# Group 2's normalised rows split and transposed by DMA instead of by TensorE, with a new order of work on every engine

## The chip, the cores and the metric

One Trainium2 chip, all eight cores. Each core runs the same program on one of the eight sequences of the batch, and no core talks to another. The time is device time of the slowest core in microseconds. Engines are named as the profile names them: PE (TensorE, matmuls and transposes, writes PSUM), PEld (its weight loads), DVE (VectorE), ACT (ScalarE), POOL (GpSimd, which does not read PSUM here), SP (SyncE, which only issues DMAs in this kernel).

## The reference

Per sequence (1024 rows of width 256), an attention-like layer with a residual and layer norm, then a gated feed-forward layer with a residual and layer norm:

```python
qkv = rms_norm(x) @ w_qkv.T;  q, k, v = split(qkv)
w = exp(rms_norm(k));  y = sigmoid(rms_norm(q)) * cumsum(w * v) / (cumsum(w) + 1e-6)
u, g = split(y @ w_swiglu.T)
x = layernorm(x + (x + (u * silu(g)) @ w_out.T))
h = silu(x @ w_gate.T / 127) * (x @ w_up.T / 127)          # 768 hidden columns
x = layernorm(x + (x + h @ w_down.T / 127))
```

## The kernel before

The 1024 rows are cut into four groups (0 to 3, `NG`) of 256 rows, two tiles of 128 rows each. Every group goes through the same stages, and the stages of different groups are interleaved on each engine:

- QK and V products on PE (`stage_qk` per tile, `stage_v` per group), squares, tanh and exp on ACT, `kv` on DVE.
- Transposes of exp(k), kv and tanh(q) on PE (`stage_t_w`, `stage_t_kv`, `stage_t_q`), cumulative sums, reciprocal and numerator on DVE, the product `y` on POOL.
- B: y times the gate and up halves of w_swiglu (`stage_b_first`, `stage_b_gate`, `stage_b_up`), silu on ACT, product p on DVE. C: p times w_out (`stage_c`), residual and statistics on DVE, the small powers on POOL, layer norm on ACT, which leaves the normalised rows x1 in `x_in`.
- X: x1 is transposed to x1T (`stage_x`, four 128x128 fp32 transposes per group into a PSUM bank). D: x1T times gate and up weights, in three slices k of 256 hidden columns per group (`stage_d_gate(k)`, `stage_d_up(k)`, k = 3g, 3g+1, 3g+2). E: h times w_down (`stage_e_high(k)`, `stage_e_low(k)`), second residual and layer norm, store.

Precision is kept by splitting fp32 operands into a high fp16 part and a low fp16 part (`_h` and `_l`, `hi` and `lo`). ACT makes the high part as a copy, DVE or POOL the low part as a subtraction. For x1T that is `x1T_hi_part` (ACT reads the PSUM bank) and `x1T_lo_part` (DVE reads the bank and the high part). Stage D waits for both.

There is no scheduler. Each engine's program is a list of calls written out by hand, and an engine runs its list strictly in that order; semaphores join the lists. The PSUM bank of each stage comes from tables at the top (`X1_BANKS` and so on), and the bare `pe.wait_ge` lines between calls on PE keep a bank from being overwritten before its reader is done. `H_LO_POOL` and `H_LO_DVE` say which engine makes the low part of h for slice k. SP's list is the loads, then the stores of the output; POOL's queue carries the gate, up and down weights.

At the start the first 256 rows are transposed by PE (`first_xT_part`), split by ACT (`first_xT_hi_part`) and DVE (`first_xT_lo_part`), and the weights of q and k, in two chunks of 128 input columns, are split by ACT (`qk_hi_part(c)`) and DVE (`qk_lo_part(c)`); `first_qk(t, c)` multiplies tile t with chunk c.

Of the kernel before, what the change touches and what calls it, by code (L numbers as in the profile page):

```python
# [5 lines left out]
FP16 = mybir.dt.float16  # L6
# [6 lines left out]
P = 128  # L13
# [17 lines left out]
WS = 256.0  # L31
DEQ = 1.0 / 127.0
# [6 lines left out]
XT_BANKS = (0, 1)  # L39
QK_BANKS = (0, 1, 3, 5, 0, 2, 6, 5)  # L40
V_BANKS = (2, 1, 1, 7)
W_BANKS = (4, 3, 2, 3)
KV_BANKS = (1, 1, 1, 7)
TQ_BANKS = (4, 3, 0, 1)
G_BANKS = (4, 3, 5, 3)
U_BANKS = (7, 6, 0, 7)
O_BANKS = (3, 5, 6, 0)
X1_BANKS = (6, 3, 2, 3)
GATE_BANKS = (2, 5, 4, 5, 5, 0, 2, 2, 0, 1, 0, 7)
UP_BANKS = (0, 2, 6, 0, 1, 1, 0, 1, 2, 7, 2, 2)  # L50
F_BANKS = (2, 3, 3)
LAST_F_BANKS = (2, 7)

F_CLOSED_HIGH, F_CLOSED_LOW = (), (2, 5, 7)


H_LO_POOL = [1, 0, 3, 4, 8, 9, 10, 11]
H_LO_DVE = [2, 5, 7, 6]


def post_ln_layer_kernel(nc, x, x_t, w_qkv_t, w_swiglu_t, w_out_t, w_gate_t, w_up_t, w_down_t, out):
# [7 lines left out]
    with ctx:  # L69
# [60 lines left out]
        nmr1 = sb("nmr1", [P, NT])  # L130
        x1T_h = sb("x1T_h", [P, NG, KC, GT], FP16)
# [64 lines left out]
        x1T_filled, x1T_hi, x1T_lo = sem("x1T_filled"), sem("x1T_hi"), sem("x1T_lo")  # L196
# [27 lines left out]
        def _(sp):  # L224
# [31 lines left out]
            load_out_weights()  # L256

# [10 lines left out]
        def _(pe):  # L268
# [134 lines left out]

            def stage_x(g):

                pe.wait_ge(x1_ready, g + 1)
                transposed(X1_BANKS[g], x_in[:, g * TT:(g + 1) * TT], x1T_filled)

            def stage_d(k, w, bank, filled):

                g, jp = k // JP, k % JP
                pe.wait_ge(x1T_hi, g + 1)
                for i in range(2):
# [4 lines left out]
                    pe.wait_ge(x1T_lo, g + 1)  # L418
# [134 lines left out]
            pe.wait_ge(ssqk_ready, 8)  # L553
            stage_c(1)
            pe.wait_ge(cumw_done, 6)
            stage_d_gate(0)
            pe.wait_ge(num_ready, 3)
            stage_d_up(0)
            pe.wait_ge(s1_ready, 2)
            stage_d_gate(1)  # L560
            pe.wait_ge(silgate_ready, 1)
            stage_d_up(1)
            stage_d_up(2)
            stage_d_gate(2)
            pe.wait_ge(silgate_ready, 2)
            pe.wait_ge(h_ready, 1)
            stage_b_first(2)
            pe.wait_ge(h_ready, 2)
# [763 lines left out]
```

## Time and profile before

| | |
|---|---|
| Median of 2 runs | 88.11 us (87.81 to 88.41) |
| The profiled execution, whole | 87.93 us |
| Its span on the slowest core (core 3) | 86.0 us |
| PE busy | 76.9 us (89%), 612 matmuls |
| DVE, ACT, POOL busy | 64.1, 54.5, 52.5 us |

```profile
## 2 busy tenths in 40 slices
PE   4996999999989989979999999999999999999200
PEld 1441556666668787968889888899888998889100
DVE  1017928999996999999999996769794919538820
ACT  5137599999988979842099354539864796650500
POOL 5104598789997977275398338872954503766900
PEclk9999999999999999999999999999999999999995
```

The page cuts the span into 40 slices of 2.15 us; each digit is the busy share of a slice in tenths. A wait for several semaphores is put down to the one that came last. A matmul's record is longer than the time until the next one can start, since matmuls overlap; the distance between starts is what a matmul costs PE.

### The profile page before, as it was taken

To read this page: it belongs to the slowest core of one execution; us is meant where nothing else is said; L and a number is where in the kernel's file an instruction comes from. 1 tells how busy PE (TensorE), PEld (TensorE's weight loads), DVE (VectorE), ACT (ScalarE), POOL (GpSimd) and SP (SyncE) were. 2 spreads that over 40 slices of the span, in tenths; PEclk is the share of its full clock that TensorE was granted. 3 is DMA by queue.
4 is the path that set the end of the run, shared out by engine and by line. 5 is a ranking of instruction groups with operands and counts; after the bars stand their busy time and mean duration, and the time that the engine had idled before them with its cause. 6 is when DMAs were issued, how large, how long until landed. Compare 5 with 4: busy or idle time off the path is not lost.

```text
span 85.8 us, 1769 instructions; the slowest of 8 cores (84.7 to 86.0 us)
## 1 busy us (share of the span) xinstructions
PE 76.5 (89%) x612; PEld 60.4 (70%) x612; DVE 64.2 (75%) x118; ACT 54.6 (64%) x130; POOL 53.0 (62%) x87
## 2 busy tenths in 40 slices
PE   4977999999989989979999999999999999999300
PEld 1431546666668787968899988899888988889200
DVE  1018928999996999999999996668894928638820
ACT  5146689999988979852099354629864796650400
POOL 5105698689997977375398438882955502776900
PEclk9999999999999999999999999999999999999985
DMA  1889997760049000002940000000012003000053
GB/s 23 159 209 243 337 358 249 86 111 0 0 45 136 10 4 4 8 0 20 107 56 0 0 8 0 0 0 0 0 51 79 0 0 122 0 8 0 0 176 69
DMA packets 5464, 5.74 MB, mean 67 GB/s; under 512 B 336, under 2 KB 4944, under 8 KB 5456
## 3 DMA queue, kind: packets, MB, share of 16 engines
q1 hardware_dynamic: 3984, 4.33, 17.5%
q0 software_dynamic: 1328, 1.18, 11.3%
q10 hardware_dynamic: 144, 0.13, 0.5%
q8 instruction: 5, 0.08, 0.4%
q14 instruction: 3, 0.02, 0.1%
HBM read 5.77 MB, written 1.05 MB: 79 GB/s over the span
## 4 chain that ended last, share of the span: by engine, by line
PE 48%; POOL 22%; ACT 8%; issue 6%; DMA 5%; DVE 4%; SPq 1%; POOLq 1%; ACTq 0%
PE ps L417 12%; PE ps L420 12%; PE ps L447 9%; POOL rqk L1191 5%; DMA qkv_st<-w_qkv_t 5%; POOL y L1198 4%; PE ps L362 3%; POOL y_l L1202 3%; POOL p_l L1206 3%; PE ps L357 3%; PE ps L356 3%; ACT junk_x L678 2%; PE ps L401 2%; POOL rx L1181 2%; PE ps L334 2%
## 5 line engine op out<-in xcount | busy, mean ns | idle before, releaser
L928 DVE RECIPROCAL rec<-cum_w 128x256 f32<-128x256 f32 x8 | 13.9, 1734 | 0.0
L1210 POOL TENSOR_TENSOR h_l<-h,h_h 128x512 f16<-128x512 f32 x8 | 9.5, 1201 | 5.4 <-ACT h_h L741 5.4
L979 DVE SCALAR_TENSOR_TENSOR h<-ps,h 128x512 f32<-128x512 f32 x12 | 7.9, 670 | 3.7 <-ACT h L737 1.9
L737 ACT ACTIVATE h<-ps 128x512 f32<-128x512 f32 x12 | 7.0, 592 | 5.1 <-PE ps L420 5.0
L1198 POOL TENSOR_TENSOR y<-y,rec 128x256 f32<-128x256 f32 x8 | 6.7, 842 | 4.7 <-DVE y L934 3.1
L741 ACT CAST h_h<-h 128x512 f16<-128x512 f32 x12 | 7.3, 615 | 3.5 <-DVE h L979 3.5
L417 PE MATMUL ps<-x1T_h,up_w 128*128 128x256 f16 x48 | 9.2, 273 | 0.0
L417 PE MATMUL ps<-x1T_h,gate_w 128*128 128x256 f16 x48 | 9.2, 273 | 0.0
L420 PE MATMUL ps<-x1T_l,gate_w 128*128 128x256 f16 x48 | 9.2, 273 | 0.0
L420 PE MATMUL ps<-x1T_l,up_w 128*128 128x256 f16 x48 | 9.2, 273 | 0.0
L357 PE MATMUL ps<-y_h,swi_lo 128*128 128x256 f16 x32 | 7.6, 273 | 0.0
L356 PE MATMUL ps<-y_h,swi_hi 128*128 128x256 f16 x32 | 7.6, 272 | 0.0
L447 PE MATMUL ps<-down_w,h_h 128*128 128x256 f16 x48 | 7.4, 273 | 0.0
L1206 POOL TENSOR_TENSOR p_l<-pr,p_h 128x512 f16<-128x512 f32 x4 | 4.6, 1158 | 4.4 <-ACT p_h L718 4.4
L447 PE MATMUL ps<-down_w,h_l 128*128 128x256 f16 x48 | 7.0, 273 | 0.0
L362 PE MATMUL ps<-y_l,swi_hi 128*128 128x256 f16 x32 | 5.6, 273 | 0.5 <-POOL y_l L1202 0.4
L1202 POOL TENSOR_TENSOR y_l<-y,y_h 128x512 f16<-128x512 f32 x4 | 4.6, 1162 | 1.5 <-ACT y_h L710 1.5
L274 PE MATMUL ps<-zeros 128*128 128x512 f16 x12 | 4.5, 516 | 1.2 <-DVE zeros L852 1.2
L752 ACT ACTIVATE s<-s,nmr,rstd 128x256 f32<-128x256 f32 x6 | 3.3, 592 | 3.2 <-POOL nmr L1234 3.2
L1191 POOL TENSOR_TENSOR rqk<-argqk,neg_half 128x4 f32<-128x4 f32 (+1 forms) x5 | 4.9, 982 | 0.6
L724 ACT ACTIVATE x_in<-x_in,nmr,rstd 128x256 f32<-128x256 f32 x8 | 4.3, 591 | 1.3 <-POOL nmr L1221 1.3
L420 PEld LDWEIGHTS ps<-x1T_l,gate_w 128*128 128x128 f16 x48 | 4.7, 98 | 0.5
(125 smaller groups left out, 221.6 us busy)
## 6 DMA issues: line engine op xcount, KB each, us to landing
qkv_st<-w_qkv_t SPq DMA_DIRECT2D x3, 256.0 KB, 4.7
xT_in<-x_t SPq DMA_DIRECT2D x3, 256.0 KB, 7.3
x_in<-x SPq DMA_DIRECT2D x3, 256.0 KB, 7.4
out<-s SPq DMA_DIRECT2D x3, 256.0 KB, 2.7
swi_st<-w_swiglu_t SPq DMA_DIRECT2D x1, 512.0 KB, 7.6
gate_w<-w_gate_t POOLq DMA_DIRECT2D x1, 384.0 KB, 6.1
up_w<-w_up_t POOLq DMA_DIRECT2D x1, 384.0 KB, 6.1
down_w<-w_down_t POOLq DMA_DIRECT2D x1, 384.0 KB, 6.6
```

Of the source, the lines that this page charges most:

```text
L356: mm(halves(bank)[:, j, :], swi_hi[:, c, cols], y_h[:, g, c, :], start=(c == 0), stop=False)
L357: mm(halves(bank)[:, j, :], swi_lo[:, c, cols], y_h[:, g, c, :], start=False, stop=False)
L362: last = mm(halves(bank)[:, j, :], swi_hi[:, c, cols], y_l[:, g, c, :], start=False, stop=(c == KC - 1))
L417: mm(dst, w[:, c, cols], x1T_h[:, g, c, :], start=(c == 0), stop=False)
L420: last = mm(dst, w[:, c, cols], x1T_l[:, g, c, :], start=False, stop=(c == KC - 1))
L447: last = mm(f_tile(g, t), part[:, k, i, t * P:(t + 1) * P], down_w[:, 2 * jp + i, :], start=opens, stop=(i == 1 and k in (F_CLOSED_LOW if ...
L741: nc.scalar.copy(h_h[:, k], h[:, k % HB]).then_inc(h_hi, 1)
L928: nc.vector.reciprocal(rec[:, g, c, :], cum_w[:, g, c, :]).then_inc(rec_ready, 1)
L979: nc.vector.scalar_tensor_tensor(h[:, k % HB], halves(UP_BANKS[k]), DEQ, h[:, k % HB], ALU.mult, ALU.mult).then_inc(h_ready, 1)
L1191: nc.gpsimd.tensor_tensor(rqk[:, tiles, :], argqk[:, tiles, :], neg_half_qk[:, 0:n1 - n0, :], ALU.pow).then_inc(rqk_ready, n1 - n0)
L1198: nc.gpsimd.tensor_mul(y[:, g, c], y[:, g, c], rec[:, g, c]).then_inc(y_ready[g], 1)
L1210: nc.gpsimd.tensor_sub(h_l[:, k], h[:, k % HB], h_h[:, k]).then_inc(h_lo_pool, 1)
```

## The change

For group 2 alone (`DMA_TURNED = (2,)`) the normalised rows are no longer transposed by PE. ACT copies `x_in` of group 2 to a high fp16 part in row form (`x1_hi_part`), DVE makes the low part (`x1_lo_part`), and SP issues four DMA transposes, two of 128x256 fp16 for each part, that write x1T_h and x1T_l directly; no PSUM bank is used. PE's stage D for group 2 waits for the two semaphores of those DMAs (32 each). The other groups are done as before.

```diff
+DMA_TURNED = (2,)
+X_ORDER = tuple(g for g in range(NG) if g not in DMA_TURNED)
...
-X1_BANKS = (6, 3, 2, 3)
+X1_BANKS = (5, 4, None, 2)
...
-F_CLOSED_HIGH, F_CLOSED_LOW = (), (2, 5, 7)
+F_CLOSED_HIGH, F_CLOSED_LOW = (2, 8), (5,)
...
-H_LO_POOL = [1, 0, 3, 4, 8, 9, 10, 11]
-H_LO_DVE = [2, 5, 7, 6]
+H_LO_POOL = [0, 1, 4, 3, 8, 9, 10, 11]
+H_LO_DVE = [2, 5, 6, 7]
...
             load_out_weights()
+
+            def turn(g, src, dst, ready, done):
+
+                i = DMA_TURNED.index(g)
+                sp.wait_ge(ready[i], 1)
+                for t in range(TT):
+                    sp.dma_start_transpose(out=dst[:, g, :, t * P:(t + 1) * P], in_=src[:, i, t, :]).then_inc(done[g], 16)
+
+            for g in DMA_TURNED:
+                turn(g, x1_h, x1T_h, x1_hi, x1T_hi)
+                turn(g, x1_l, x1T_l, x1_lo, x1T_lo)
...
+            def wait_x1T(part, g):
+
+                pe.wait_ge(part[g], 16 * TT if g in DMA_TURNED else 1)
...
-                pe.wait_ge(x1T_hi, g + 1)
+                wait_x1T(x1T_hi, g)
...
+            def x1_hi_part(g):
+                act.wait_ge(x1_ready, g + 1)
+                i = DMA_TURNED.index(g)
+                nc.scalar.copy(x1_h[:, i], x_in[:, g * TT:(g + 1) * TT, :]).then_inc(x1_hi[i], 1)
...
+            def x1_lo_part(g):
+                i = DMA_TURNED.index(g)
+                dve.wait_ge(x1_hi[i], 1)
+                nc.vector.tensor_sub(x1_l[:, i], x_in[:, g * TT:(g + 1) * TT, :], x1_h[:, i]).then_inc(x1_lo[i], 1)
```

Besides, the lists of calls of PE, ACT, DVE and POOL are written in another order, and nearly every PSUM bank is another one. At the start ACT now does both squares of x and both copies of the first rows ahead of the first weight cast. The rest of this section shows three places; in a row stand the line, the operation, what it writes and reads, and the semaphores that it waits for.

DVE at the start of the program, where the low parts of the first rows (`xT_l`) and of the q and k weights (`qkv_lo`) are made, before the change:

```order
L888 TENSOR_TENSOR xT_l<-ps,xT_h 128x2x128 [waits first_xT_hi]
L864 SCALAR_TENSOR_TENSOR qkv_lo<-qkv_st,qkv_hi 128x512 [waits qk_hi_done0]
L888 TENSOR_TENSOR xT_l<-ps,xT_h 128x2x128 [waits first_xT_hi]
L864 SCALAR_TENSOR_TENSOR qkv_lo<-qkv_st,qkv_hi 128x512 [waits qk_hi_done1]
L869 TENSOR_SCALAR qkv_hi<-qkv_st 128x2x256 [waits v_loaded]
L873 SCALAR_TENSOR_TENSOR qkv_lo<-qkv_st,qkv_hi 128x2x256 [waits v_hi_done]
```
The same place after it:

```order
L902 TENSOR_TENSOR xT_l<-ps,xT_h 128x2x128 [waits first_xT_hi]
L878 SCALAR_TENSOR_TENSOR qkv_lo<-qkv_st,qkv_hi 128x512 [waits qk_hi_done0]
L878 SCALAR_TENSOR_TENSOR qkv_lo<-qkv_st,qkv_hi 128x512 [waits qk_hi_done1]
L902 TENSOR_TENSOR xT_l<-ps,xT_h 128x2x128 [waits first_xT_hi]
L883 TENSOR_SCALAR qkv_hi<-qkv_st 128x2x256 [waits v_loaded]
L887 SCALAR_TENSOR_TENSOR qkv_lo<-qkv_st,qkv_hi 128x2x256 [waits v_hi_done]
```
The low part of the second weight chunk moved ahead of that of the second tile of rows.

POOL from the product y of group 0 on (`y`), with the powers for the next tiles (`argqk`, `rqk`, `rx`) and the low part `y_l` of group 0, before the change:

```order
L1165 TENSOR_TENSOR xT_l<-xT_in,xT_h 128x2x256 [waits xT_hi3]
L1198 TENSOR_TENSOR y<-y,rec 128x256 [waits rec_ready,num_ready] x2
L1181 TENSOR_TENSOR rx<-argx,neg_half 128x2 [waits argx_ready]
L1152 DMA up_w<-w_up_t 128x2x768
L1202 TENSOR_TENSOR y_l<-y,y_h 128x512 [waits y_hi]
L1188 TENSOR_TENSOR argqk<-ssqk,eps_qk 128x4 [waits eps_qk_ready,ssqk_ready]
L1191 TENSOR_TENSOR rqk<-argqk,neg_half 128x4 [waits argqk_ready]
```
The same place after it:

```order
L1200 TENSOR_TENSOR rx<-argx,neg_half 128x2 [waits argx_ready]
L1217 TENSOR_TENSOR y<-y,rec 128x256 [waits rec_ready,num_ready] x2
L1207 TENSOR_TENSOR argqk<-ssqk,eps_qk 128x4 [waits eps_qk_ready,ssqk_ready]
L1210 TENSOR_TENSOR rqk<-argqk,neg_half 128x4 [waits argqk_ready]
L1221 TENSOR_TENSOR y_l<-y,y_h 128x512 [waits y_hi]
```
The low part of x for group 3 went behind y and y_l, and one pair argqk and rqk came between y and y_l.

PE at the transposes of group 2 before the change, that is the four `ident,x_in` matmuls, an E stage with the low part of slice 3, and the beginning of C of group 3 (`p_h`); D of group 2 begins some 15 rows further on:

```order
L334 MATMUL ps<-ident,x_in 128x128 [waits x1_ready,s2_ready]
L334 MATMUL ps<-ident,x_in 128x128 x3
L447 MATMUL ps<-down_w,h_l 128x256 [waits h_lo_pool]
L447 MATMUL ps<-down_w,h_l 128x256 x3
L397 MATMUL ps<-wo_hi,p_h 128x256 [waits p_hi,silgate_ready]
L398 MATMUL ps<-wo_lo,p_h 128x256
```
PE after the change ahead of the same D stage (`gate_w` with `x1T_h`, slice 6), from the end of C of group 3 on (E with the low part of slice 3, the high and the low part of slice 5, then D):

```order
L470 MATMUL ps<-down_w,h_l 128x256 [waits h_lo_pool]
L470 MATMUL ps<-down_w,h_l 128x256 x3
L470 MATMUL ps<-down_w,h_h 128x256 [waits h_hi]
L470 MATMUL ps<-down_w,h_h 128x256 x3
L470 MATMUL ps<-down_w,h_l 128x256 [waits h_lo_dve]
L470 MATMUL ps<-down_w,h_l 128x256 x3
L440 MATMUL ps<-x1T_h,gate_w 128x256 [waits x1T_hi2,h_ready]
L440 MATMUL ps<-x1T_h,gate_w 128x256
L443 MATMUL ps<-x1T_l,gate_w 128x256 [waits x1T_lo2]
```
The transposes are gone, three E stages stand directly ahead of D of group 2, and that D stage waits for `x1T_hi2` and `x1T_lo2`, which the DMAs raise.

## Rows read from the trace of the kernel before

**Rows 1.** First line of the page.
```profile
span 86.0 us, 1769 instructions; the slowest of 8 cores (84.7 to 86.0 us)
```

**Rows 2.** Busy time by window: PE, PEld, DVE, ACT, POOL, PEclk, DMA share, GB/s.
```profile
38.00:80.00 42.00, 41.71 (x384) 37.46 (x384) 33.26 (x65) 23.56 (x43) 25.00 (x34) 1.00 0.12 23
```

**Rows 3.** List of waits, core 3: total us, times, longest us.
```profile
PEld ps L401 <- POOL p_l L1206: 1.4, 2, 0.8
...
PEld ps L362 <- POOL y_l L1202: 1.0, 2, 0.6
```

**Rows 4.** Timeline of PE, start: start us, us, what ran.
```profile
10.31 0.27 PE L326 MATMUL ps<-qkv_hi,xT_h 128*128 128x256 f16 x1
```

**Rows 5.** Timeline of ACT and DVE, start; the tile qkv_st.
```profile
6.19 0.63 ACT L653 ACTIVATE qkv_hi<-qkv_st 128x512 f16<-128x512 f32 x1 [1.46 <-DMA qkv_st<-w_qkv_t]
...
7.38 0.63 ACT L653 ACTIVATE qkv_hi<-qkv_st 128x512 f16<-128x512 f32 x1
...
8.04 0.69 DVE L864 SCALAR_TENSOR_TENSOR qkv_lo<-qkv_st,qkv_hi 128x512 f16<-128x512 f32 x1
...
L236 SPq DMA_DIRECT2D qkv_st<-w_qkv_t x3: 422/429/432, 1.6 to 2.6; - x3
...
DMA to landing us min/median/max: 4.5/4.9/5.4
```

**Rows 6.** Timeline of PE, 39 to 80 us.
```profile
39.17 0.38 PE L417 MATMUL ps<-x1T_h,gate_w 128*128 128x256 f16 x2
...
59.70 0.60 PE L334 MATMUL ps<-ident,x_in 128*128 128x128 f32 x4
...
79.79 0.38 PE L447 MATMUL ps<-down_w,h_l 128*128 128x256 f16 x2
```

**Rows 7.** Timeline of POOL and PE; in brackets idle time before, its releaser.
```profile
23.78 1.17 POOL L1202 TENSOR_TENSOR y_l<-y,y_h 128x512 f16<-128x512 f32 x1
...
25.24 1.03 POOL L1191 TENSOR_TENSOR rqk<-argqk,neg_half 128x4 f32<-128x4 f32 x1
...
25.00 0.39 PE L362 MATMUL ps<-y_l,swi_hi 128*128 128x256 f16 x2 [0.40 <-POOL y_l L1202]
...
38.29 0.39 PE L401 MATMUL ps<-wo_hi,p_l 128*128 128x256 f16 x2 [0.49 <-POOL p_l L1206]
```

**Rows 8.** Timeline of DVE, POOL, ACT, DVE: group 2's norm and split.
```profile
50.09 1.74 DVE L928 RECIPROCAL rec<-cum_w 128x256 f32<-128x256 f32 x1
...
54.22 0.69 DVE L955 SCALAR_TENSOR_TENSOR x_in<-ps,x_in 128x512 f32<-128x512 f32 x1 [1.25 <-PE ps L401]
54.94 0.75 DVE L961 BATCH_NORM_STATS2 st<-x_in 128x6 f32<-128x256 f32 x2
...
56.27 0.70 POOL L1215 TENSOR_TENSOR rstd<-mv,neg_half 128x2 f32<-128x2 f32 x1
57.07 0.52 POOL L1221 TENSOR_SCALAR nmr<-mv,rstd 128x1 f32<-128x1 f32 x2
...
57.77 1.08 ACT L724 ACTIVATE x_in<-x_in,nmr,rstd 128x256 f32<-128x256 f32 x2
...
60.33 0.59 ACT L730 CAST x1T_h<-ps 128x512 f16<-128x512 f32 x1 [0.34 <-PE ps L334]
...
61.01 0.68 DVE L973 TENSOR_TENSOR x1T_l<-ps,x1T_h 128x512 f16<-128x512 f32 x1
```

**Rows 9.** DMA issues: count, KB each, median us from issue to landing.
```profile
out<-s SPq DMA_DIRECT2D x3, 256.0 KB, 2.8
...
x_in<-x SPq DMA_DIRECT2D x2, 128.0 KB, 2.5
wo_st<-w_out_t SPq DMA_DIRECT2D x1, 256.0 KB, 8.8
```

**Rows 10.** Timeline of POOL and DVE, end.
```profile
77.47 1.16 POOL L1210 TENSOR_TENSOR h_l<-h,h_h 128x512 f16<-128x512 f32 x1 [0.88 <-ACT h_h L741]
...
79.33 0.42 DVE L1016 SCALAR_TENSOR_TENSOR s<-ps,x_in 128x256 f32<-128x256 f32 x1 [0.19 <-PE ps L447]
```

More of the change, by code:

```diff
@@ L195, in post_ln_layer_kernel @@
         x1_ready = sem("x1_ready")
-        x1T_filled, x1T_hi, x1T_lo = sem("x1T_filled"), sem("x1T_hi"), sem("x1T_lo")
+        x1T_filled = sem("x1T_filled")
+        x1T_hi = [sem(f"x1T_hi{g}") for g in range(NG)]
+        x1T_lo = [sem(f"x1T_lo{g}") for g in range(NG)]
+        x1_hi = [sem(f"x1_hi{g}") for g in DMA_TURNED]
+        x1_lo = [sem(f"x1_lo{g}") for g in DMA_TURNED]
         gate_filled, up_filled = sem("gate_filled"), sem("up_filled")
@@ L561, in _ @@
[L561 to L565, printed above, removed]
+            stage_b_first(2)
             pe.wait_ge(h_ready, 1)
[L567 to L568 removed]
             stage_e_high(0)
             stage_b_gate(2)
+            stage_e_low(0)
+            stage_b_up(2)
             stage_e_high(1)
+            pe.wait_ge(cumkv_done, 8)
+            stage_d_gate(2)
@@ new lines, in _ @@
+            stage_e_high(4)
+            pe.wait_ge(p_ready, 4)
+            stage_c(3)
+            stage_e_low(3)
+            stage_e_high(5)
+            stage_e_low(5)
+            pe.wait_ge(h_ready, 5)
+            stage_d_gate(6)
+            pe.wait_ge(silg_ready, 4)
+            stage_d_gate(7)
+            pe.wait_ge(s2_ready, 2)
+            stage_d_up(6)
+            pe.wait_ge(silgate_ready, 6)
+            stage_d_up(7)
+            pe.wait_ge(silgate_ready, 7)
+            stage_d_up(8)
@@ L622, in _ @@
+            pe.wait_ge(silgate_ready, 8)
+            stage_x(3)
+            pe.wait_ge(h_ready, 6)
+            stage_e_high(6)
+            pe.wait_ge(s1_ready, 4)
             stage_d_gate(8)
-            pe.wait_ge(h_ready, 8)
+            stage_e_low(6)
+            stage_e_high(7)
+            stage_e_low(7)
             stage_d_gate(9)
-            stage_e_high(6)
-            pe.wait_ge(p_ready, 4)
+            pe.wait_ge(h_ready, 9)
             stage_d_up(9)
+            stage_d_gate(10)
@@ L728, in x1T_hi_part @@
             def x1T_hi_part(g):
-                act.wait_ge(x1T_filled, g + 1)
-                nc.scalar.copy(x1T_h[:, g], halves(X1_BANKS[g])).then_inc(x1T_hi, 1)
+                act.wait_ge(x1T_filled, X_ORDER.index(g) + 1)
+                nc.scalar.copy(x1T_h[:, g], halves(X1_BANKS[g])).then_inc(x1T_hi[g], 1)
             def silu_gate(k):
@@ L971, in x1T_lo_part @@
             def x1T_lo_part(g):
-                dve.wait_ge(x1T_hi, g + 1)
-                nc.vector.tensor_sub(x1T_l[:, g], halves(X1_BANKS[g]), x1T_h[:, g]).then_inc(x1T_lo, 1)
+                dve.wait_ge(x1T_hi[g], 1)
+                nc.vector.tensor_sub(x1T_l[:, g], halves(X1_BANKS[g]), x1T_h[:, g]).then_inc(x1T_lo[g], 1)
+            def x1_lo_part(g):
+                i = DMA_TURNED.index(g)
+                dve.wait_ge(x1_hi[i], 1)
+                nc.vector.tensor_sub(x1_l[:, i], x_in[:, g * TT:(g + 1) * TT, :], x1_h[:, i]).then_inc(x1_lo[i], 1)
             def h_product(k):
```

324 lines of the change are left out of this document (147 added, 177 removed).

## Prediction

> **What bounds the kernel now.** I read the page's first line first: the cores' spans run from 84.7 to 86.0 us, and the slowest is the one profiled [rows 1]; the whole execution took 87.93 us, so 1.93 us lie outside the span. Next the busy time by window, but not its busy column: a matmul record of 256 columns lasts 0.27 us [rows 4] while the next one starts much sooner. In 38 to 80 us there are 384 matmuls in 42.0 us, 0.109 us each [rows 2], which is the bare pace of 256 columns at the full granted clock (1.00, 2.4 GHz). So from 39.17 us, where the first gate matmul starts, to 79.79 us PE never waits; it is the bound, and each matmul taken away there is worth its pace. Before that PE waits. From 10.31 us (end of the first four query-key products) to 39.17 us [rows 4, 6] it has 172 issues of 0.109 us (V, transposes, B and C stages) and 36 of 512 columns at 0.216 us (QK), 26.6 us of work in 28.9 us: 2.3 us idle. The list of waits names who ends it: POOL's low parts p_l (1.4 us) and y_l (1.0 us) [rows 3]. The end follows PE: its last matmuls start at 79.79 us and the DVE's last residual at 79.33 us [rows 6, 10], and from the latter to 86.0 us a fixed tail of 6.7 us runs.
>
> **The change, part by part.** (1) *Four transposes leave PE.* Group 2's stage x, four matmuls from 59.70 us on [rows 6], has the pace of the others, 4 x 0.109 = 0.44 us of a stretch without idle time. Gain 0.44 us, if nothing new makes PE wait.
>
> (2) *The copy and the subtraction stay*, on the same engines, from SBUF in place of PSUM: the cast 0.59 us on ACT, the low part 0.68 us on DVE [rows 8]. DVE has slack there (33.3 us busy of 42 [rows 2]). No gain or loss.
>
> (3) *Four DMA transposes* of 128x256 fp16 (64 KB) on SP's queue, behind the loads and ahead of the stores of the output, so nobody else waits behind them but the first store, whose data come later. When are they needed? By the new order, c(2) of PE is followed by six gate or up stages (8 matmuls each), b of group 3 (24), eight e halves (4 each) and c(3) (12) before d_gate(6): 116 matmuls, 12.7 us. Against this runs: DVE ends a reciprocal of 1.7 us and does the residual 0.69, a product h, two statistics in 0.75 and the variance; POOL rstd and nmr 0.70 and 0.52; ACT two normalisations 1.08, cast 0.59; DVE low part 0.68 [rows 8]. With the engines' new order I get, counted from c(2)'s end, +1.4 us for the residual, +3.0 for the variance, +4.3 for nmr, +5.4 for layer norm, +6.0 for the high half and +6.7 for the low half. So the two high transposes have 6.7 us and the two low ones 6.2 us (PE asks for the low half 0.2 us later). The trace has no transposing DMA. Lower bound: a 128 KB load on an idle queue, 2.5 us to landing; the 256 KB stores of the output in a quiet stretch, 2.8 us; upper bound: the last load of the crowded start, 8.8 us [rows 9]. Bytes are fewer and the queue is as idle as for the stores, so I take 2.8 us for each, issues of 0.5 us one after the other: the low half lands about 4 us after it is ready, 2 us before PE asks. Cost zero, covered by those 116 matmuls; with 8.8 us it would be 8.8 + 0.5 - 6.2 = 3 us late.
> The Trainium skill (VectorE: DVE Perf Modes, The three transpose paths) gives 1309 ns for one DMA transpose of 128x128 bf16 against 390 ns on TensorE. An estimate from that page alone, eight such blocks strictly one after another, is 10.5 us, 4 us too late; if the figure is mostly latency that overlaps, it would be hidden. The same notes (Advanced Engine Details and Errata, X-Bar Transpose) say transposing DMAs are as fast as plain ones, which would leave the margin whole; no row here can tell the two apart.
>
> (4) *The start.* PE's second half of tile 0 waits for qkv_lo of chunk 1, which DVE began at 8.04 us only because ACT's cast for it began at 7.38 us, behind a square and a copy, and DVE had the second xT_l in front [rows 5]. In the new order ACT does both squares and both copies before the first weight cast (they fall into its wait before 6.19 us [rows 5]), and DVE does qkv_lo of chunk 1 before the second xT_l. The weights of chunk 1, issued at 2.1 us, land at 7.0 us by the median of 4.9 us [rows 5]: cast 7.1 to 7.6, low part 7.7 to 8.3. PE then takes its chunk-1 low product at 8.4 us, and with that one and the six of 0.216 us behind it leaves the first products at 9.9 us in place of 10.31 [rows 4]. Gain 0.4 us. No gain if those weights land as late as 7.4 us, as on another core they may.
>
> (5) *Waits in the middle.* I went through the new order up to the first gate stage with the durations of before. Example: y of group 0. The numerator now stands before the second reciprocal, so POOL can start y at 18.9 us; y_h follows at 21.6 us and b_first(0) runs at 21.7 us, ahead of the V and QK stages that it followed before. But POOL then has argqk and rqk (1.03 us) ahead of y_l (1.17 us) [rows 7], so y_l is ready at 23.5 us where PE wants it at 23.0: 0.5 us idle, as large as the 0.40 us that the old order had there [rows 7]. In the same way: 0.3 us at the first two transposes, 0.2 us at b_first(0), 0.3 us for y_l of group 1, 0.2 us around stage x(0), 0.4 us for p_l of group 1 (0.49 before [rows 7]). Sum 1.9 us against 2.3 us: gain 0.4 us. The first gate stage then starts at 39.17 - 0.4 - 0.4 = 38.4 us.
>
> (6) *From there to the end* the new order's later waits (h_l, p_l, x1T of group 1) came out met by 0.3 us or more, up to the last: h_l(11), on POOL 1.16 us [rows 10] after h_l(10), is ready at 77.9 us and PE comes for it 0.1 to 0.2 us earlier. Loss 0.2 us.
>
> Sum: -0.44 - 0.4 - 0.4 + 0.2 = -1.0 us: the slowest core's span 85.0 us, the profiled execution 86.9 us; the median of the runs (88.11) lies 0.18 us above the profiled one, so I forecast 87.1 us.
>
> **The rivals.** *A, transposes late (slower).* Place: PE ahead of d_gate(6), near 62.4 us. The stretch behind it has no idle time, so lateness goes to the end one to one. It decides once it exceeds the 1.0 us gained, that is when the low pair needs over 7.2 us from ready to landed; over 2% slower needs 2.8 us late, 9 us in all. For it: the price is unseen, and four in a row on one queue may add up (1.6 us each uses the margin). Against: 64 KB each, an idle queue, 6.2 us. At 8.8 us: 87.1 + 3.1 = 90.2 us. If each waited for the landing of the one before it, at 2.5 us each [rows 9], the last would land 10 us after the first high half is ready, at c(2)'s end + 16.0 us against 12.9: 3.1 us late, again 90.2 us. (The Trainium skill's 1309 ns per block, above, points the same way if blocks don't overlap.)
> *B, the new order brings nothing.* Its gains are sums of small waits, each off by 0.1 us or more, and another core may become the slowest (spread 1.3 us). Then only the transposes remain: 88.11 - 0.44 = 87.7 us, up to 88.3 with one new wait.
> *C, more gain.* If y_l and p_l arrive in time, the remaining 1.9 us of idle time shrinks to about 1 and the start gains as computed: 86.2 us.
> *D, the transposes are not worth PE's time,* because PE would wait at x(2)'s old place anyway: excluded by the pace of rows 2, no idle time after 39.17 us.
>
> **How the numbers follow.** My sum 0.54 (own range 86.5 to 87.6), A 0.16 (half of it within 2%, half slower), B 0.16, C 0.14. About 2% is what a measurement of this kernel can tell from no change: below 86.35 us faster, above 89.87 us slower. Faster: C's 0.14 and 0.04 of the sum's low side, 0.18; slower 0.08; within 0.74. The range leaves out some of C below 86.0 and the worse half of A above 89.2.
>
> **What would show it.** PE's start of the first gate stage near 38.4 us (steps 4, 5: first products end at 9.9 us); 0.109 us per matmul with no gap before d_gate(6) (step 3), the four transposes 3 to 4 us from issue to landing; PE's last matmuls near 78.8 us (step 6). A gap before x1T_h or x1T_l of group 2 ended by a DMA would prove A, an unchanged 39.2 us B. A loss elsewhere after 39 us would prove step 6 wrong.

## The result, and the profile after

| | before | after |
|---|---|---|
| Median of the runs | 87.98 us (lowest 87.57, 19 runs) | 88.77 us (lowest 88.23, 20 runs) |
| Ratio to before | 1 | 1.0091, 95% interval 1.0065 to 1.0117 |
| Profiled execution, whole; span | 87.93; 86.0 us | 88.77; 86.7 us |

The change costs 0.8 us, 0.9%: less than 2%, but the interval leaves no doubt of the sign. The forecast was 87.1 us.

The page of the kernel after; it shows core 1, the slowest of its eight. Its first line answers [rows 1]:

```profile
span 86.7 us, 1759 instructions; the slowest of 8 cores (85.1 to 86.7 us)
...
PE 76.9 (89%) x608; PEld 59.7 (69%) x608; DVE 65.3 (75%) x118; ACT 55.6 (64%) x130; POOL 52.6 (61%) x87
...
DMA packets 6616, 6.01 MB, mean 69 GB/s; under 512 B 1488, under 2 KB 6096, under 8 KB 6608
```

Four matmuls fewer (612 to 608), as announced, and a longer span. The window that held 384 matmuls before [rows 2] now holds 377 (first fence below), 0.8 us of PE's work less. Not all of it was lost behind the first gate stage: on core 1 that stage starts at 40.61 us, so the window takes in a wait for p_l of 0.4 us that belongs to the middle. The list of waits (second fence; total us, times, longest us) names a releaser that was not there before, DVE's h_l:

```profile
38.00:80.00 42.00, 41.23 (x377) 36.54 (x378) 34.01 (x61) 24.80 (x45) 23.31 (x32) 1.00 0.15 30
```

```profile
PEld ps L381 <- POOL y_l L1221: 0.9, 2, 0.5
...
PEld ps L470 <- DVE h_l L1003: 0.8, 1, 0.8
...
PEld ps L420 <- POOL p_l L1225: 0.5, 1, 0.5
```

Now PE's timeline on core 1 (start us, us, what ran, in brackets the idle time before and its releaser): end of the first query-key products, b_first(0), b_gate(0), the first gate stage, e_low(2), gate stage 6, and the last matmuls. It answers [rows 4, 6, 7].

```profile
11.03 0.27 PE L345 MATMUL ps<-qkv_hi,xT_h 128*128 128x256 f16 x1
...
23.70 0.27 PE L375 MATMUL ps<-y_h,swi_hi 128*128 128x256 f16 x1 [0.39 <-ACT y_h L719]
...
25.40 0.39 PE L381 MATMUL ps<-y_l,swi_hi 128*128 128x256 f16 x2 [0.22 <-POOL y_l L1221]
...
40.61 0.27 PE L440 MATMUL ps<-x1T_h,gate_w 128*128 128x256 f16 x1
...
56.98 0.38 PE L443 MATMUL ps<-x1T_l,gate_w 128*128 128x256 f16 x2
57.88 0.61 PE L470 MATMUL ps<-down_w,h_l 128*128 128x256 f16 x4 [0.52 <-DVE h_l L1003]
...
65.53 0.38 PE L443 MATMUL ps<-x1T_l,gate_w 128*128 128x256 f16 x2
...
80.38 0.38 PE L470 MATMUL ps<-down_w,h_h 128*128 128x256 f16 x2
80.82 0.39 PE L470 MATMUL ps<-down_w,h_l 128*128 128x256 f16 x2
...
81.70 0.38 PE L470 MATMUL ps<-down_w,h_l 128*128 128x256 f16 x2
```

One core's absolute times depend on when its weights landed, so the stretches between landmarks say more. They are differences of such rows on each core, averaged over the eight: start of the products with V (11.03 here), first gate stage (40.61), last matmul (81.70).

| mean of 8 cores, us | start of V | V to first gate | first gate to last matmul | V to last matmul |
|---|---|---|---|---|
| before | 10.21 | 29.02 | 40.62 | 69.64 |
| after | 10.17 | 29.44 | 41.10 | 70.54 |
| the prediction's sum | 9.9 | 28.5 | 40.4 | 68.9 |

V to the last matmul grew by 0.90 us; the run medians differ by 0.80. What follows PE's last row of matmuls isn't equal in the two profiles: on core 3 before, 6.2 us pass from 79.79 us to the end of the span, on core 1 after, 5.0 us from 81.70; the means over eight cores are 5.6 and 5.1 us. So the span of the slowest core grew by 0.7 us only, though its last matmuls come 1.9 us later. That is no gain of the change: five other kernels below with the same four DMA transposes have means of 5.5 to 5.8 us. The start gained 0.04 us, the middle lost 0.4 us where 0.4 was to be gained, and the back lost 0.48 us where the forecast had a gain of 0.24. The back stretch is 41.09 to 41.11 us on all eight cores, so its loss is no accident of a landing. It has two places, to be read in the rows above from the distance between starts: two matmuls (0.22 us) start at 56.98 us and the next at 57.88 us, 0.68 us late, and from 80.38 to 80.82 us there are 0.22 us more than two matmuls need. 40.62 - 0.44 + 0.68 + 0.22 = 41.08 us: the whole stretch.

**What made h_l(2) late.** DVE and POOL on core 1 at that place:

```profile
56.26 1.56 DVE L1003 TENSOR_TENSOR h_l<-h,h_h 128x512 f16<-128x512 f32 x1
...
56.12 1.15 POOL L1221 TENSOR_TENSOR y_l<-y,y_h 128x512 f16<-128x512 f32 x1
```

The same subtraction takes 0.65 to 0.69 us elsewhere. Here it started 0.14 us after POOL's, and ended at 57.82 us, 0.55 us after POOL's end at 57.27: it stood still while POOL ran and did nearly all of its own work afterwards. Both read two fp32 tensors in SBUF. The middle shows the same with the roles changed:

```profile
20.92 1.41 DVE L892 SCALAR_TENSOR_TENSOR swi_lo<-swi_st,swi_hi 128x1024 f16<-128x1024 f32 x1
...
20.52 2.40 POOL L1217 TENSOR_TENSOR y<-y,rec 128x256 f32<-128x256 f32 x2
```

POOL's product y takes 0.72 us alone; two took 2.40, because the second waited for DVE's swi_lo (end 22.33 us) and ended 0.6 us after it, at 22.92. y_h followed at 22.94 to 23.56 us, and PE, which by the distance between starts could have taken it 0.56 us before 23.70, waited. The rule is in the Trainium skill (SBUF — State Buffer, SBUF: two separate sides): DVE, in an operation with two SBUF inputs, and GpSimd, in one that reads SBUF, share a port pair that is an exclusive lock, and the second to come is blocked until the first has finished. The trace agrees, in both directions (1.56 for 0.68, 2.40 for 1.44 us). And the kernel before had it as well, at a place where it cost PE little:

```profile
19.85 1.21 DVE L878 SCALAR_TENSOR_TENSOR swi_lo<-swi_st,swi_hi 128x1024 f16<-128x1024 f32 x1
...
20.01 2.33 POOL L1198 TENSOR_TENSOR y<-y,rec 128x256 f32<-128x256 f32 x2 [0.21 <-DVE y L934]
```

**The DMA transposes were hidden.** DVE's low half, the issues on SP, and the median landing (last column) on core 1:

```profile
57.97 0.69 DVE L992 TENSOR_TENSOR x_l<-x_in,x_h 128x512 f16<-128x512 f32 x1
...
57.97 2.49 SPq L271 DMA_TRANSPOSE x1T_h<-x_h  x2
60.50 2.47 SPq L271 DMA_TRANSPOSE x1T_l<-x_l  x2
...
x1T_h<-x_h SPq DMA_TRANSPOSE x2, 2.3
x1T_l<-x_l SPq DMA_TRANSPOSE x2, 2.3
```

Each issue holds SP 1.2 us, so the fourth starts at 61.8 us and lands at 64.1 us, 5.4 us after the low half was ready; PE asks at 65.5 us. The margin is 1.4 us, and 0.68 us of it is there only because PE lost that time at h_l(2) on the way. In the kernels below where that wait is gone, it is 0.6 to 0.8 us on every core whose landings take 2.3 to 2.4 us.

### The profile page after: what moved, and what is told of

It reads as the page before. It is cut to its first block, busy times and chain, and to the rows that moved or that the text cites. A ratio compares the mean times of both kernels' runs of the same rounds, so it can differ in the third digit from the quotient of the medians.

```text
span 86.7 us, 1759 instructions; the slowest of 8 cores (85.1 to 86.7 us)
## 1 busy us (share of the span) xinstructions
PE 76.9 (89%) x608; PEld 59.7 (69%) x608; DVE 65.3 (75%) x118; ACT 55.6 (64%) x130; POOL 52.6 (61%) x87
## 4 chain that ended last, share of the span: by engine, by line
PE 48%; POOL 19%; ACT 11%; DMA 7%; issue 5%; DVE 4%; SPq 1%; POOLq 1%; ACTq 0%
PE ps L443 11%; PE ps L440 11%; PE ps L470 9%; DMA qkv_st<-w_qkv_t 7%; POOL rqk L1210 5%; PE ps L381 3%; ACT junk_qk L695 3%; POOL y_l L1221 3%; POOL h_l L1229 3%; POOL y L1217 2%; ACT junk_qk L697 2%; PE ps L375 2%; PE ps L376 2%; DVE h_l L1003 2%; PE ps L420 2%
## 5 line engine op out<-in xcount | busy, mean ns | idle before, releaser
L470 PE MATMUL ps<-down_w,h_l 128*128 128x256 f16 x48 | 7.5, 273 | 0.6 <-DVE h_l L1003 0.5
L470 PEld LDWEIGHTS ps<-down_w,h_l 128*128 128x128 f16 x48 | 4.5, 98 | 1.7 <-DVE h_l L1003 0.8
L719 ACT CAST y_h<-y 128x512 f16<-128x512 f32 x4 | 2.5, 618 | 4.4 <-POOL y L1217 4.4
```

The costliest lines, as they stand in the source:

```text
L470: last = mm(f_tile(g, t), part[:, k, i, t * P:(t + 1) * P], down_w[:, 2 * jp + i, :], start=opens, stop=(i == 1 and k in (F_CLOSED_LOW if ...
```

## The experiments

Theory A: the DMA transposes cost nothing, and the loss is made of port clashes and of chains that the new order left without room. Rivals: the transposes themselves cost (C), or PE would lose the time somewhere anyway (B). Ratios are to the kernel before; stretches are means over eight cores.

### POOL's y_l(3) moved away from h_l(2)

```diff
-            rstd1_rows(2)
-            minus_mean_rstd1(2)
             y_lo_part(3)
+            rstd1_rows(2)
+            minus_mean_rstd1(2)
```


> The changed kernel with one task moved on POOL: the low half of y of group 3 stands ahead of the two pow and mean steps of group 2 and not behind them. Theory A (the loss after the first gate stage is one clash): the subtraction h_l(2) on DVE took 1.56 us in the changed kernel because POOL's y_l(3) ran at the same time; apart from it, it takes 0.68 us again, PE's wait of 0.5 to 0.8 us for it is gone on every core, and the time falls by 0.6 to 0.9 us, from 1.009 of before to 1.000 to 1.003. Theory B (PE waits there for something else, and the long subtraction is only a symptom): DVE's subtraction becomes short but PE's wait stays or turns up at the next stage, and the time stays at 1.007 or more.

Measured 1.0078 (1.0047 to 1.0109), back stretch 40.88 us. The clash is gone, most of its price is not:

```profile
54.97 0.68 DVE L1003 TENSOR_TENSOR h_l<-h,h_h 128x512 f16<-128x512 f32 x1
...
60.39 1.16 POOL L1225 TENSOR_TENSOR p_l<-pr,p_h 128x512 f16<-128x512 f32 x1
...
61.61 0.39 PE L420 MATMUL ps<-wo_hi,p_l 128*128 128x256 f16 x2 [0.30 <-POOL p_l L1225]
```

DVE is back at 0.68 us and PE no longer waits for h_l(2), but POOL now runs y_l(3) ahead of group 2's rstd, the layer norm comes later, with it the two h_l and p_l(3) on POOL, and PE waits 0.45 us at stage c(3). 41.10 - 0.68 + 0.45 = 40.87: theory A named the cause, B was right on what the cure was worth. (Its own reading, that the long subtraction is only a symptom, doesn't follow: the wait at h_l(2) went with it.)

### The order after, group 2 turned by PE again

```diff
             stage_b_up(3)
+            stage_x(2)
...
             layer_norm1(2)
-            x1_hi_part(2)
...
             p_hi_part(3)
+            x1T_hi_part(2)
...
             h_lo_part(2)
-            x1_lo_part(2)
...
             h_lo_part(5)
+            x1T_lo_part(2)
```


> The changed kernel's order with group 2 turned by PE again: four transposes in front of the up stage 5, the copy on ACT behind p_hi(3), the subtraction on DVE behind h_lo(5); no DMA transposes and no fp16 copies. Theory A (the DMA transposes are hidden and cost nothing, the loss is the new order): PE's last matmul ends 0.44 us later than in the changed kernel, the clash on h_l(2) stays, and the ratio to before goes from 1.009 to 1.014. Theory C (the DMA transposes cost the time, by their traffic or by what waits for them): without them the ratio falls to 1.004 or below.

Measured 1.0189 (1.0146 to 1.0232), back stretch 41.83 us: 0.73 us more than with DMA. 0.44 are the transposes. The other 0.28 us is a wait ahead of an up stage: DVE's subtraction now stands in front of two residuals, and PE needs the bank that the second frees. The ratio is above the 1.014 of theory A, mostly by that second part, and C falls; the DMA way is worth 0.7 us in this order, more than the prediction gave it.

### The order before, group 2 turned by DMA

```diff
-            stage_x(2)
...
             layer_norm1(2)
+            x1_hi_part(2)
...
-            x1T_hi_part(2)
...
             residual2(0)
+            x1_lo_part(2)
...
-            x1T_lo_part(2)
```


> The kernel before in its own order, with only group 2's transposes made by DMA: the cast directly behind the layer norm of group 2 on ACT, the subtraction behind residual2(0) on DVE, both transposes issued by SP, no transposes on PE. From the changed kernel's trace 6.15 us pass from the end of the cast's input to the landing of the low half. The layer norm ends at 59.3 on core 7, the cast at 59.9, so the high half lands near 63.4 and the low half near 65.9; gate stage 6 would ask at 62.7 and 63.0. Theory A: PE waits there for 2.3 to 2.9 us, and the time is 90.2 to 90.8 us (ratio 1.025 to 1.033). Theory D (the DMA way was never tight, so the new order was not needed for it): ratio 0.995 to 1.005.

Measured 1.0584 (1.0518 to 1.065), worse than either theory. On four cores PE waited 2.1 to 2.2 us for the low half, as theory A had it with its lower figure, and the back took 43.4 us, 3.2 us more than 40.62 - 0.44; 0.7 us of it are two waits at c(3) that the expectation had not counted (ACT's copy stands ahead of p_hi(3)). On three others each low transpose landed 3.8 to 4.4 us after its issue, not 2.4, the second one held SP 2.7 us, and PE waited 3.6 us. The profile is of the longest of four executions (94.02 us); the next (93.42 us) has a core of the same kind, 91.6 us at a mean granted clock of 0.951. The low half on such a core (core 3; min/median/max), PE's row, and its window row (PE, PEld, DVE, ACT, POOL busy, PEclk, DMA share, GB/s) before and after that wait:

```profile
L271 SPq DMA_TRANSPOSE x1T_l<-x_l x2: 1216/1945/2674, 62.3 to 63.5; - x2
...
DMA to landing us min/median/max: 3.8/4.0/4.2
```

```profile
67.36 0.61 PE L443 MATMUL ps<-x1T_l,gate_w 128*128 128x256 f16 x2 [3.58 <-DMA x1T_l<-x_l]
```

```profile
56.00:60.00 4.00, 4.00 (x39) 3.57 (x37) 2.98 (x7) 2.50 (x5) 1.70 (x4) 1.00 0.00 0
...
67.00:71.00 4.00, 3.64 (x18) 2.60 (x19) 0.00 (x0) 1.58 (x3) 0.00 (x0) 0.50 0.19 66
```

Behind the wait the granted clock is 0.50, the lower of its two levels, and 18 matmuls fill 3.64 us where 39 filled 4.00; the back took 47.4 us there. The clock doesn't follow from the length of that one wait alone: on the eighth core (core 7) PE waited 2.1 us as on the first four, whose granted clock stayed at 1.00, and yet its clock over 66 to 70 us was 0.57 and its back 45.0 us. Theory D falls: the transposes did need a new order around them, and a missed landing can cost more than the wait.

### Before's front joined to after's back

The lists of PE, ACT, DVE and POOL are those of before up to stage c(1) (PE), x1T_hi(0), x1T_lo(0) and the load of down_w, with before's banks renumbered.

> The order of before on every engine up to the output projection of group 1 (PE, ACT, DVE, POOL, with before's banks, renumbered), and from the first gate stage on the order of the changed kernel with its DMA transposes. Theory A (front and back of the new order each lose on their own: 0.5 us between the first product with V and the first gate stage, and 0.9 us of waits behind it, against 0.44 us of transposes taken away and 0.5 us of a shorter end): the first product with V to the first gate stage takes 28.9 us as before and not 29.5, the back stays at 41.1 us, and the ratio is 1.001 to 1.005. Theory E (the front's loss is only that of landings, other on each execution): the ratio stays at 1.007 to 1.011.

Measured 1.0120 (1.0077 to 1.0163), above what either theory gave: V to first gate 29.00 us, as before, but the back 41.75 us. The front's loss belongs to the new front's order, and theory E falls by the front, not by the ratio. The wait for h_l(2) is still there (0.6 us). The back, though, was drawn for the other front, and PE meets two new waits (core 1):

```profile
43.30 0.27 PE L375 MATMUL ps<-y_h,swi_hi 128*128 128x256 f16 x1 [0.24 <-ACT y_h L726]
...
44.59 0.60 PE L470 MATMUL ps<-down_w,h_h 128*128 128x256 f16 x4 [0.26 <-DMA down_w<-w_down_t]
```

### PE asks for h_l(2) later; the clash stays

```diff
             stage_d_gate(5)
-            stage_e_low(2)
+            stage_e_high(2)
...
             stage_e_high(3)
-            stage_e_high(2)
+            stage_e_low(2)
```


> The changed kernel with two matmul stages of PE exchanged: e_high(2) stands where e_low(2) stood (behind gate stage 5), e_low(2) three stages later, behind e_high(3); the clash of DVE's h_l(2) with POOL's y_l(3) is left as it is. Theory A (PE loses 0.68 us there only because it asks for h_l(2) too early): DVE's subtraction still takes about 1.56 us, PE has no wait for it, the stretch from the first gate stage to the last matmul falls from 41.10 to about 40.4 us on every core, and the ratio to before from 1.009 to about 1.002. Theory B (behind that wait the chain of the last product of h binds, which is already 0.2 us late): part of the gain is given back at another wait, as in the run with y_l(3) moved, and the ratio stays at 1.006 or more.

Measured 1.0035 (1.0011 to 1.0059), back 40.40 us on every core, as forecast. The subtraction is as slow as it was, and nobody waits (core 4):

```profile
56.67 1.57 DVE L1003 TENSOR_TENSOR h_l<-h,h_h 128x512 f16<-128x512 f32 x1
```

Exchanging two calls on PE gives back 0.7 us, where taking the clash away gave 0.2. B falls for this place.

### swi_lo one place later

```diff
             reciprocal_w(0, 1)
-            swi_lo_part()
             kv_tile(2)
+            swi_lo_part()
```


> The changed kernel with one task of DVE moved by one place: swi_lo (1.39 us, two inputs in SBUF) stands behind kv_tile(2) and not ahead of it. In the changed kernel POOL's second product y (0.72 us alone) begins beside it and ends only 0.7 us after it, y_h ends at 21.9 on core 7 and PE waits 0.58 us for it and 0.39 us for y_l. Theory A (the middle's loss is the same kind of clash): POOL's two products take 1.4 to 1.5 us and not 2.39, the two waits shrink to 0.1 to 0.3 in sum, V to the first gate stage falls from 29.5 by 0.5 to 0.7 us, and the ratio from 1.009 to 1.001 to 1.004. Theory B (what comes later in the middle is bound by DVE, whose order has no room): the waits go but come back at the p_l(1) or the second y, and the ratio stays at 1.007 or more.

Measured 1.0130 (1.0090 to 1.0171), V to first gate 29.38 us: nothing gained. Core 0, DVE, POOL, PE:

```profile
20.65 1.67 DVE L892 SCALAR_TENSOR_TENSOR swi_lo<-swi_st,swi_hi 128x1024 f16<-128x1024 f32 x1
...
19.83 1.41 POOL L1217 TENSOR_TENSOR y<-y,rec 128x256 f32<-128x256 f32 x2
21.25 1.13 POOL L1207 TENSOR_TENSOR argqk<-ssqk,eps_qk 128x4 f32<-128x4 f32 x1
...
24.71 0.39 PE L381 MATMUL ps<-y_l,swi_hi 128*128 128x256 f16 x2 [0.64 <-POOL y_l L1221]
```

The products take 1.41 us on seven cores, as theory A had it (on core 1 swi_lo still falls between them), but swi_lo then takes the port as they end, and the next victim is an addition of four columns, 1.13 us for 0.20. y_l behind it is as late as before, and PE's wait moved from y_h to y_l. The clash shows once more, the cure is not one.

### The three moves together

```diff
             stage_e_high(7)
-            stage_e_low(7)
             stage_d_gate(9)
...
             stage_d_up(11)
+            stage_e_low(7)
```


> The changed kernel with both moves (e_low(2) later on PE, swi_lo behind kv_tile(2) on DVE) and a third: e_low(7) moved behind up stage 11 on PE, so that the last product of h has 0.44 us more until PE asks for its low half (it was 0.22 us late). Theory A: the gains add, 0.67 + 0.6 + 0.2 = 1.5 us, and the ratio is 0.990 to 0.994, under the kernel before. Theory B (the bounds behind the removed waits take over): 1.000 or more.

Measured 1.0021 (0.9997 to 1.0045). The back is 40.18 us on every core, that is 40.62 - 0.44: no idle time at all. The third move closed the 0.22 us at h_l(11). The front stayed at 29.54 us, so the swi_lo move gave nothing here either; the expectation had counted 0.6 us there, and with it the ratio of theory A, 0.990 to 0.994, missed.

### The same, turned by PE

> The tuned kernel of the run before (e_low(2) and e_low(7) later on PE, swi_lo behind kv_tile(2)) with group 2 turned by PE again, as in the earlier run on the changed kernel: four transposes ahead of up stage 5, the copy on ACT behind p_hi(3), the subtraction on DVE behind h_lo(5). It prices the DMA transposes in an order that has no clash: its pair is the tuned kernel. Theory A (the DMA way is fully hidden and saves what it takes off PE, and DVE's subtraction off a busy place): first gate stage to last matmul 40.18 + 0.44 = 40.6 us, 40.9 with the 0.28 us wait at up stage 6 or 7 that the earlier run had; ratio to before 1.007 to 1.010 against 1.002 of tuned. Theory C (DMA transposes cost something outside PE's count, for instance in landings of the output): ratio 1.004 or less though PE ends later.

Measured 1.0098 (1.0063 to 1.0134) against 1.0021, back 40.91 us: 0.73 us again. The DMA transposes pay in an order without waits behind the first gate stage too. The 0.28 us wait, PE and DVE on core 3:

```profile
66.17 0.38 PE L442 MATMUL ps<-x1T_l,gate_w 128*128 128x256 f16 x2
66.67 0.39 PE L439 MATMUL ps<-x1T_h,up_w 128*128 128x256 f16 x2
...
63.62 0.68 DVE L987 TENSOR_TENSOR x1T_l<-ps,x1T_h 128x512 f16<-128x512 f32 x1
64.22 0.68 DVE L969 SCALAR_TENSOR_TENSOR x_in<-ps,x_in 128x512 f32<-128x512 f32 x1
...
65.97 0.65 DVE L1009 SCALAR_TENSOR_TENSOR s<-ps,x_in 128x512 f32<-128x512 f32 x1
```

The up stage starts 0.05 us after the second residual (`s`) ends.

### Before's front, repaired back

> The order of before up to the output projection of group 1, the changed kernel's order behind it with the two moves that took PE's waits away (e_low(2), e_low(7)), and the load of down_w issued ahead of p_l(1) on POOL, where POOL idles for 1.9 us. Theory A (what is left of the loss is only the new front, 29.5 against 28.9 us): front 28.9, back 40.18 plus the 0.41 us wait for y_h(2) and 0.1 to 0.2 us that the hybrid showed, 40.7 in all, ratio 0.998 to 1.003. Theory F (the two halves only fit together as drawn): back 41.2 or more, ratio 1.005 or more.

Measured 1.0023 (0.9996 to 1.0050), 29.06 and 40.70 us. Forecast and found agree; what the front gives, the wait for y_h(2) takes.

### swi_lo without its second SBUF input

```diff
-                nc.vector.scalar_tensor_tensor(swi_lo[:, :, :], swi_st[:, :, :], WS, swi_hi[:, :, :], ALU.mult,
-                                               ALU.subtract).then_inc(swi_lo_done, 1)
+                for c in range(KC):
+                    last = nc.vector.scalar_tensor_tensor(swi_lo[:, c, :], swi_st[:, c, :], WS, ps[:, 6, :], ALU.mult,
+                                                          ALU.subtract)
+                last.then_inc(swi_lo_done, 1)
```


> The changed kernel with e_low(2) and e_low(7) later on PE (back stretch 40.18 us) and DVE's swi_lo left in its own place with its own size, but as two halves whose second input is a PSUM bank and no longer swi_hi in SBUF; PE's transposes of q of group 1 wait for it. This leaves the low part of the swiglu weights out of the result, so only its time is read. It asks whether the middle's loss is the shared access of DVE and POOL to SBUF. Theory A (it is): POOL's two products y take 1.4 us, its next addition stays at 0.2 us, PE's waits for y_h(0) and y_l(0) of 0.58 and 0.39 us go, V to the first gate stage falls from 29.55 to 28.6 us, what the prediction had, V to the last matmul is 68.8 us against 69.6 of before, and the ratio is 0.989 to 0.993. Theory G (DVE's and ACT's queues bound the middle whatever POOL does): the products are short, but the stretch stays at 29.2 us or more and the ratio at 0.998 or more.

Measured 0.9861 (0.9823 to 0.9898), V to first gate 28.64 us, back 40.18 us. What it leaves in swi_lo is not the low part of the weights, so only the time is read. DVE's operation has the same place and nearly the same length, in two halves, and one input sits in PSUM (core 5):

```profile
20.78 1.22 DVE L894 SCALAR_TENSOR_TENSOR swi_lo<-swi_st,ps 128x512 f16<-128x512 f32 x2
...
20.37 1.41 POOL L1220 TENSOR_TENSOR y<-y,rec 128x256 f32<-128x256 f32 x2
21.80 0.20 POOL L1210 TENSOR_TENSOR argqk<-ssqk,eps_qk 128x4 f32<-128x4 f32 x1
```

Products and halves overlap, and none is longer than alone. POOL is not slowed, PE's waits for y_h(0) and y_l(0) are gone, and 0.9 us with them. Theory G falls. 28.64 us is close to the 28.5 us that the prediction had, but part of that is luck. Four waits that it named are there in about its size (0.3 us at the first transposes, 0.3 at y_l of group 1, 0.2 at stage x(0), 0.4 at p_l of group 1). The other two, 0.2 us at b_first(0) and 0.5 us at y_l of group 0, are not, and 0.7 us stand in places that it did not name: 0.3 us at y_h of group 1 and 0.2 us each at the transposes of kv of group 0 and of tanh(q) of group 1.

### POOL's queue in the front redrawn, without and with DMA transposes

```diff
             rx_power(2)
-            load_up()
             y_lo_part(0)
...
-            rx_power(3)
             p_lo_part(0)
+            rx_power(3)
             y_product(1, 0)
             y_product(1, 1)
+            load_up()
```

On the joined and repaired kernel:

> The kernel of the earlier run that had before's front and the changed kernel's back, with POOL's own queue drawn anew in the front: y_l(0) directly behind its inputs and no longer behind the issue of up_w (0.80 us), p_l(0) ahead of the pow step of group 3 (0.70 us), the issue of up_w where POOL idled. Theory A (PE's waits for y_l(0), 0.56 us, and p_l(0), 0.53 us, are POOL's queue and nothing else): both go, about 0.45 us comes back at y_h(1), V to the first gate stage falls from 28.9 to 28.2 or 28.3 us, the back stays at 40.7, and the ratio is 0.992 to 0.996. Theory B (the chain behind gives it all back, as in the run with swi_lo moved): 28.8 us or more and 1.000 or more.

and on the kernel before:

> The kernel before with the same edit of POOL's queue alone and all four groups turned by PE. It tells what of the run beside it belongs to the DMA transposes: the front should fall by the same 0.6 us to 28.2 or 28.3 us, the back stay at 40.62 us, and the ratio be 0.992 to 0.995, equal to the run beside it within 0.3 per cent, if the DMA transposes' 0.44 us is spent on the 0.41 us wait for y_h(2) that the joined order has. If the back opens new waits (its order was drawn for the later front), it is 0.997 or more.

Measured 0.9970 (0.9942 to 0.9997), 28.56 and 40.80 us, and 0.9959 (0.9931 to 0.9987), 28.45 and 40.62 us. Both are faster than before, by 0.3 and 0.4%, less than the expected ratios. One reason is that the front came to 28.3 us on about half of the cores only and to 28.4 to 29.3 on the others; the rest stays open. In the second one V to the last matmul fell by 0.57 us and the time by 0.36. In the joined kernel one core of eight waited for a low half whose second transpose landed after 3.8 us (core 7):

```profile
64.45 0.39 PE L443 MATMUL ps<-x1T_l,gate_w 128*128 128x256 f16 x2 [0.53 <-DMA x1T_l<-x_l]
```

The intervals overlap, so the two can't be told apart. The simpler one keeps all four groups on PE and moves two calls on POOL's list; the DMA transposes' 0.44 us goes, in the joined order, into the wait for y_h(2) and a shorter one behind it.

All runs side by side, means of eight cores; the last two columns are V to last matmul less that of before, and what the run times say (ratio less 1, times 88 us):

| kernel | V to gate | gate to last | difference | by run times |
|---|---|---|---|---|
| after | 29.44 | 41.10 | +0.90 | +0.80 |
| y_l(3) moved | 29.49 | 40.88 | +0.73 | +0.69 |
| after, turned by PE | 29.53 | 41.83 | +1.72 | +1.66 |
| before, turned by DMA | 29.09 | 45.04 | +4.49 | +5.14 |
| joined | 29.00 | 41.75 | +1.11 | +1.06 |
| e_low(2) later | 29.52 | 40.40 | +0.28 | +0.31 |
| swi_lo later | 29.38 | 41.09 | +0.83 | +1.14 |
| three moves | 29.54 | 40.18 | +0.08 | +0.18 |
| three moves, PE | 29.35 | 40.91 | +0.62 | +0.86 |
| joined, repaired | 29.06 | 40.70 | +0.12 | +0.20 |
| swi_lo from PSUM | 28.64 | 40.18 | -0.82 | -1.22 |
| joined, POOL redrawn | 28.56 | 40.80 | -0.28 | -0.26 |
| before, POOL redrawn | 28.45 | 40.62 | -0.57 | -0.36 |

## Why the prediction was wrong

**Step 1, four transposes, 0.44 us: right.** With the waits closed the back is 40.18 us against 40.62.

**Step 2, "DVE has slack there. No gain or loss": right in the sum, not in its reason.** Slack over a window is no slack at a place. Turned by PE in the new order, the subtraction stands ahead of two residuals and costs 0.28 us; from SBUF it runs in a gap. In the kernel before it cost nothing, as PE never waits behind the first gate stage there.

**Step 3, transposes hidden: right, with two sizes off.** The issue was taken as 0.5 us and is 1.2; the landing as 2.8 us and is 2.35. The low half landed 5.4 us after it was ready, not 4, inside the 6.2 that it had, so the 2 us to spare were 0.7. Rival A didn't happen here; before's order with DMA transposes shows it at full size. There the prediction quoted two rules of the Trainium skill. From the first (VectorE: DVE Perf Modes, The three transpose paths) it had the estimate of 10.5 us for eight blocks strictly one after another; from the first issue at 57.97 us to the last landing at 64.1 us pass 6.1 us, so they overlap. By the second (Advanced Engine Details and Errata, X-Bar Transpose) transposing DMAs are as fast as plain ones. That agrees with the landing (2.35 us against 2.5 and 2.8 [rows 9]), not with the issue: four plain ones of 0.43 us [rows 5] and one landing would be about 4 us.

**Step 4, start 0.4 us: failed.** V starts at 10.17 us against 10.21 in the mean. Of the two moves, the one on DVE was worth nothing: the low part of chunk 1 follows the end of ACT's cast in both kernels (7.38 + 0.63 and then 8.04 us in [rows 5]), so the xT_l in front of it had held up nothing. The one on ACT did what it was for, on few cores. The cast now begins 0.02 us after chunk 1 has landed on all eight; before, it began 0.3 to 0.45 us after the landing on three, core 3 of [rows 5] among them, and 0.02 us after it on the other five. That is 0.14 us in the mean. On cores 0 and 3, where V then waits for its own weights, it is lost again. On most cores the landing of chunk 1 decides, and on core 1 it came late:

```profile
8.10 0.63 ACT L662 ACTIVATE qkv_hi<-qkv_st 128x512 f16<-128x512 f32 x1 [1.01 <-DMA qkv_st<-w_qkv_t]
```

The prediction had named this as the case of no gain, and taken the other. It worked its gain out from core 3 alone, one of the three cores that had something to gain.

**Step 5, waits in the middle 2.3 to 1.9 us: failed, and it was the larger part of the miss** (0.94 of the 1.64 us between 68.9 and 70.54). The example had y start at 18.9 us and y_h follow at 21.6, so it used durations but not who was running beside whom: swi_lo was moved by the new order so that it falls between the two products. PE then waits 0.56 us for y_h(0), where 0.2 us were forecast, and 0.39 us for y_l(0). Without the clash both waits are gone and the stretch is 28.64 us. The step's other fault, 0.7 us of waits in other places than named, didn't show in its sum.

**Step 6, "came out met by 0.3 us or more", loss 0.2 us: failed for h_l(2), right for h_l(11).** h_l(2) is 0.68 us alone and took 1.56, because y_l(3) was on POOL. That is 0.88 us more, and PE lost 0.68 us of it on every core: even the margin was 0.2 us and not 0.3. The loss at h_l(11) was the 0.22 us forecast. The prediction had given the sign for this, a loss elsewhere after 39 us.

**The tail, "fixed, 6.7 us": not fixed.** PE's last matmuls came 2.9 us later than forecast on the slowest core (81.70 us against 78.8), its span is 1.7 us longer than the forecast 85.0. The 1.2 us between them is luck: what follows PE's last row took 5.2 to 6.2 us on the cores before, the longest on core 3 from which the 6.7 us were read, and 5.0 to 5.5 us after.

Rival B ("the new order brings nothing") was nearest in time, but it too ended at 88.3 us at most. What was missing was a rival that makes the moved order slower by itself, and the trace of before had the row for it: two products y in 2.33 us beside swi_lo, against 0.7 us for one elsewhere.

## To carry to other kernels

Before a hand-drawn order is trusted, look for pairs of DVE and POOL operations that both read two SBUF tensors, and price the second as ending at the first one's end plus its own length; a place on the list is safe only if its neighbour in time on the other engine is. Where such a pair can't be parted, let the consumer come later: exchanging two calls on PE gave back 0.7 us, moving the clash gave 0.0 to 0.2. And judge an order by the stretches between landmarks on all cores: in the kernel after the back stretch repeated to 0.02 us where spans differed by 1.6 us.

## Not expected of the hardware

- The blocked operation stands still and is not merely slowed: 1.56 us for 0.68, 1.13 us for an addition of four columns that takes 0.20. In four pairs here the delay was what was left of the other when the blocked one started, less 0.12 to 0.14 us, whatever the blocked one's own length: h_l(2) 0.88 us late with 1.01 us left of POOL's, y 0.99 with 1.12, the small addition 0.93 with 1.07, swi_lo 0.20 with 0.32.
- With one input in PSUM in place of SBUF, DVE's operation of 1.22 us beside POOL blocked nobody.
- A DMA transpose of 128x256 fp16 from SBUF to SBUF holds SP 1.2 us at issue and lands 2.3 to 2.4 us after the issue starts in 75 of 80 core profiles of ten kernels. In the other five, one or both of the low half's two took 3.8 to 4.4 us. Why stays open.
- After a wait of 3.6 us PE ran at granted clock 0.50 from 67 to 71 us, at half its pace. After one of 2.1 us, in the same kernel, the clock stayed at 1.00 on four cores and fell on a fifth (0.57 over 66 to 70 us).
